# Depthwise convolution on sixteen 32x32 tiles of the array instead of four 64x64 tiles and VectorE

### What is the reference?

```python
h = conv(x, dw_w, 3x3, padding 1, one filter per channel)     # depthwise, x group-normalised
h = relu(bn1(h + dw_b))
h = where(max |h| over the channel's pixels < 4.0, 0, h)      # whole channels are pruned
h = conv(h, pw_w, 1x1)                                         # pointwise, 512 -> 512 channels
h = relu(bn2(h + pw_b))
h = where(max |h| over the channel's pixels < 0.001, 0, h)
return x + h
```

### What was edited?

- The depthwise convolution runs on sixteen 32x32 tiles of the array. A chunk is 8 rows, 512 pixels, of a tile of 128 channels, one PSUM bank; 32 chunks to an image. A product (one tap with one pair of parts) of a chunk is four matmuls with 32x32 diagonal weights, one for each quarter of the partitions. 27 products make a chunk: nine taps times three pairs of parts.
- Four chunks are in work at once, each started 6.75 products after the one before, and product by product their matmuls are interleaved, sixteen to a pack, 237 packs to an image. Chunk j writes the quarters of its channels turned by j mod 4, so that the four chunks use different tiles of the array. Nothing reads moved rows, and the moves by DMA are gone.
- VectorE does no tap. It makes the hidden layer's high part, with the maximum over the chunk accumulated; ScalarE does scale, shift and ReLU alone. Both run by chunks of 512; so does GpSimd's low part.
- As the channels of a chunk are turned, the scalars of the activation are turned by four small matmuls, the prune flags likewise, and the pointwise weights are held in four turned copies of an output tile: loaded by DMA per output tile (1 MB), masked by VectorE for the first output tile and by GpSimd for the other three.

```diff
-SIDE_TAPS = (0, 2, 3, 5, 6, 8)
-MID_TAP = 4
-SWAP_SLOTS = 3
+TAPS = 9
+PRODUCTS = 3 * TAPS
+LANES = 4
...
+    Q = P // LANES
+    CHUNKS = T * NC
+    LOW_FROM = 2 * TAPS
+
+    def start_of(c):
+
+        return (PRODUCTS * c + LANES - 1) // LANES
+
+    PACKS = start_of(CHUNKS - 1) + PRODUCTS
+    CHUNK_BANK = (4, 5, 0, 1, 3, 2)
...
+            def load_w(b, u):
+
+                dst = w_rot[u % 2].rearrange("p m t s c -> p m (t s c)")
+                for m in range(LANES):
+                    for first, end, shift in ((0, P - m * Q, m * Q), (P - m * Q, P, m * Q - P)):
+                        if first < end:
+                            sp.dma_start(dst[first:end, m, :],
+                                         w_dram[u, first + shift:end + shift, :]).then_inc(wl_in[u % 2], 16)
...
+                def hide_all(u):
+                    pool.wait_ge(wl_in[u % 2], nth(wl_in[u % 2], b, (u // 2 + 1) * (2 * LANES - 1)))
+                    if u == 1:
+                        pool.wait_ge(mask1_ok, nth(mask1_ok, b, 2))
+                    for m in range(LANES):
+                        v = w_rot[u % 2].rearrange("p m t s c -> p m t (s c)")[:, m]
+                        ins = pool.tensor_tensor(v, v, mask1[:, :, m].unsqueeze(2).to_broadcast([P, T, 2 * P]),
+                                                 ALU.mult)
+                    ins.then_inc(wp_ok, 1)
...
+                for c in range(CHUNKS):
+                    t, j = c // NC, c % NC
+                    pool.wait_ge(hhi_ok, nth(hhi_ok, b, c + 1))
+                    pool.tensor_tensor(hid[:, j, t, 1, :], work[:, c % 4, :], hid[:, j, t, 0, :],
+                                       ALU.subtract).then_inc(hlo_ok, 1)
+                    if c in (NC + 1, 2 * NC + 1):
+                        diagonals(t + 1)
...
+            def hidden(b, c):
+                t, j = c // NC, c % NC
+                if t == 0:
+                    act.wait_ge(edge_ok, nth(edge_ok, b, c + 1))
+                else:
+                    act.wait_ge(dwp_ok, nth(dwp_ok, b, c + 1))
+                if c >= 4:
+                    act.wait_ge(hlo_ok, nth(hlo_ok, b, c - 3))
+                act.activation(work[:, c % 4, :], banks[:, CHUNK_BANK[c % 6], :], ACT.Relu,
+                               bias=rot[:, j % LANES, T + t:T + t + 1],
+                               scale=rot[:, j % LANES, t:t + 1]).then_inc(h32_ok, 1)
+                for n in range(NQ - NR):
+                    if image_after(n) == c:
+                        image(b, n + NR)
...
+            def hidden_high(b, c):
+
+                t, j = c // NC, c % NC
+                dve.wait_ge(h32_ok, nth(h32_ok, b, c + 1))
+                dve.tensor_scalar(hid[:, j, t, 0, :], work[:, c % 4, :], 1.0, 0.0, ALU.mult, ALU.max,
+                                  accum_out=hov[:, t, j:j + 1]).then_inc(hhi_ok, 1)
+
+
+            def flags(b, t):
+                dve.wait_ge(hhi_ok, nth(hhi_ok, b, (t + 1) * NC))
+                dve.tensor_tensor(highest[:, t, :], hov[:, t, 0:LANES], hov[:, t, LANES:NC], ALU.max).then_inc(high_ok, 1)
+                dve.wait_ge(high_ok, nth(high_ok, b, t + 1))
+                dve.tensor_scalar(flag16[:, t], highest[:, t, :].unsqueeze(1).to_broadcast([P, 2, LANES]),
+                                  DW_THRESH, None, ALU.is_ge).then_inc(flag_ok, 1)
+
+
+            def masks(b, k):
+                dve.wait_ge(spread_ok, nth(spread_ok, b, k + 1))
+                tiles = slice(0, T - 1) if k == 0 else slice(T - 1, T)
+                dve.tensor_scalar(mask1[:, tiles, :], mask_ps[:, tiles, :], 0.5, None, ALU.is_gt).then_inc(mask1_ok, 1)
+                dve.wait_ge(mask1_ok, nth(mask1_ok, b, k + 1))
+
+
+            def hide(b, t):
+                dve.wait_ge(wl_in[0], nth(wl_in[0], b, 2 * LANES - 1))
+                for m in range(LANES):
+                    v = w_rot[0][:, m, t].rearrange("p s c -> p (s c)")
+                    ins = dve.tensor_scalar(v, v, mask1[:, t, m:m + 1], None, ALU.mult)
+                ins.then_inc(wv_ok, 1)
...
+                image_low(b, 3)
+                take_rot(b)
+
+                for n in range(NQ):
+                    if n < NR:
+                        lines(b, 2 * n)
+                    if n + 5 < NQ:
+                        add_x(b, n + 5)
+                    if n < NR:
+                        lines(b, 2 * n + 1)
+                    hidden_high(b, 2 * n)
+                    hidden_high(b, 2 * n + 1)
+                    if n % NR == NR - 1:
+                        flags(b, n // NR)
+                    if 0 < n and n + 3 < NQ:
+                        image_low(b, n + 3)
+                    if n == NQ - NR:
+                        masks(b, 0)
+                        for t in range(T - 1):
+                            hide(b, t)
+                masks(b, 1)
+                hide(b, T - 1)
...
+            def chunk_waits(b, c):
+                t, j = c // NC, c % NC
+                n = c // 2
                 if j == 0:
                     pe.wait_ge(diag_ok, nth(diag_ok, b, t + 1))
-                if n == 0:
+                if c == 0:
                     pe.wait_ge(x1_ok, nth(x1_ok, b, 1))
-                if n == 1:
-                    pe.wait_ge(c_var, nth(c_var, b, 1))
-                if n == 2:
+                    pe.wait_ge(zero_ok, nth(zero_ok, b, 1))
+                if c == 2:
                     pe.wait_ge(x1_ok, nth(x1_ok, b, 3))
-                if n >= 3:
-                    pe.wait_ge(h32_ok, nth(h32_ok, b, n - 2))
-                k_sw = n % SWAP_SLOTS
-                out = [banks[:, DW_BANK[n % 3] + h, :].rearrange("p (h w) -> p h w", w=WW) for h in range(2)]
-                here = SIDE_TAPS if MID_TAP in on_vector(n) else SIDE_TAPS + (MID_TAP,)
-                pe.wait_ge(ihi_ok, nth(ihi_ok, b, n + 1))
-                if n < NR:
-                    pe.wait_ge(zero_ok, nth(zero_ok, b, 1))
-                else:
-                    pe.wait_ge(rim_ok, nth(rim_ok, b, n - NR + 1))
-                pe.wait_ge(sw_hi[k_sw], 32 * swap_use(b, n))
-                for xs in range(2):
-                    if xs == 1 and n == 0:
-                        sum_moments()
-                        square_moments(b)
-                    if xs == 1 and n + NR < NQ:
-                        recon(b, n + NR)
-                    if xs == 1 and n == 0:
-                        group_moments(b)
-                    if xs == 1:
-                        pe.wait_ge(img_ok, nth(img_ok, b, n + 1))
-                        pe.wait_ge(sw_lo[k_sw], 32 * swap_use(b, n))
-                    for i, k in enumerate(here):
-                        dy, dx = k // 3, k % 3
-                        r = j * ROWS + dy
-                        for ws in range(2 - xs):
-                            first, end = i == 0 and ws + xs == 0, i == len(here) - 1 and xs == 1
-                            mm(out[1][0:H], diag[0:H, t % 2, ws, i, 0, :], img16[0:H, xs, r + HR:r + ROWS, dx:dx + WW],
-                               start=first, stop=end)
-                            mm(out[1][H:P], diag[0:H, t % 2, ws, i, 1, :], swap[0:H, k_sw, xs, dy:dy + HR, dx:dx + WW],
-                               start=first, stop=end)
-                            mm(out[0][0:H], diag[H:P, t % 2, ws, i, 1, :], swap[H:P, k_sw, xs, dy:dy + HR, dx:dx + WW],
-                               start=first, stop=end)
-                            ins = mm(out[0][H:P], diag[H:P, t % 2, ws, i, 0, :], img16[H:P, xs, r:r + HR, dx:dx + WW],
-                                     start=first, stop=end)
-                ins.then_inc(dwp_ok, 1)
+                if c == 5:
+                    pe.wait_ge(rot_ok, nth(rot_ok, b, 1))
...
+            def product(b, c, p):
+
+
+                t, j = c // NC, c % NC
+                if p == 0:
+                    chunk_waits(b, c)
+                if p == LOW_FROM and c % 2 == 0:
+                    pe.wait_ge(img_ok, nth(img_ok, b, c // 2 + 1))
+                xs = int(p >= LOW_FROM)
+                k, ws = (p - LOW_FROM, 0) if xs else (p // 2, p % 2)
+                dy, dx = k // 3, k % 3
+                for at in range(LANES):
+                    src, dst = (at + j) % LANES, at
+                    ins = mm(banks[dst * Q:(dst + 1) * Q, CHUNK_BANK[c % 6], :].rearrange("p (h w) -> p h w", w=WW),
+                             diag[src * Q:(src + 1) * Q, t % 2, ws, k, :],
+                             img16[src * Q:(src + 1) * Q, xs, j * HR + dy:(j + 1) * HR + dy, dx:dx + WW],
+                             start=(p == 0), stop=(p == PRODUCTS - 1))
+                if p == PRODUCTS - 1:
+                    ins.then_inc(dwp_ok, 1)
+
+
+            def depthwise(b):
+                for i in range(PACKS):
+                    for q in range(NR, NQ):
+                        if i == start_of(2 * q - 7):
+                            if q == NR:
+                                sum_moments()
+                                square_moments(b)
```

(127 more changed lines are left out.)

222 lines of the change are left out of this document (76 added, 146 removed).

### What did one profiled run look like?

How to read it: one execution, slowest core, us unless ns; L and a number is a source line. 1 busy time by engine, 2 the same in 40 slices (tenths; PEclk the granted TensorE clock), 3 DMA queues, 4 the chain that set the end, 5 groups by cost and what they waited for, 6 DMA issues and landing times.

```text
span 692.7 us, 16720 instructions; the slowest of 8 cores (687.6 to 692.7 us)
## 1 busy us (share of the span) xinstructions
PE 591.6 (85%) x7273; PEld 336.5 (49%) x7273; DVE 454.6 (66%) x692; ACT 364.9 (53%) x521; POOL 190.9 (28%) x134
## 2 busy tenths in 40 slices
PE   0344979989889999899967979899979999999993
PEld 0313864847444445344434774748444444444441
DVE  4789683626459999874668775445459999812333
ACT  0467452212319897757445943122325988775552
POOL 1442113232104674401220411332203665410000
PEclk9975999999989999999998999999989999999997
DMA  8800010002355632702616130000365542003333
GB/s 245 308 2 1 3 64 1 3 1 69 118 160 145 158 101 63 242 29 94 193 50 243 62 123 2 3 1 5 120 171 143 161 126 66 21 4 118 122 122 121
DMA packets 28410, 65.56 MB, mean 95 GB/s; under 512 B 5898, under 2 KB 14130, under 8 KB 26930
## 3 DMA queue, kind: packets, MB, share of 16 engines
q1 hardware_dynamic: 27760, 64.35, 30.5%
q10 hardware_dynamic: 578, 0.15, 0.1%
HBM read 35.82 MB, written 17.83 MB: 77 GB/s over the span
## 4 chain that ended last, share of the span: by engine, by line
PE 42%; DVE 41%; DMA 6%; issue 5%; ACT 5%; POOL 1%; SPq 0%; DVEq 0%; ACTq 0%
PE banks L1471 15%; DVE banks L1037 12%; PE banks L1298 9%; PE banks L1331 7%; DVE feat L969 5%; DVE feat L1065 4%; DVE pad L998 4%; PE banks L1338 3%; DVE bn_s L821 3%; PE banks L1314 2%; DVE small L844 2%; DMA pad<-x 2%; DMA y<-feat 2%; DMA att<-pad 1%; PE banks L1444 1%
## 5 line engine op out<-in xcount | busy, mean ns | idle before, releaser
L1471 PE MATMUL banks<-pix,w 128*128 128x512 f16 x768 | 172.5, 385 | 1.2 <-ACT work L659 0.7
L1444 PE MATMUL banks<-pad,diag 64*64 64x512 f16 x648 | 149.5, 385 | 7.5 <-DMA att<-pad 7.5
L1446 PE MATMUL banks<-att,diag 64*64 64x512 f16 x648 | 149.5, 385 | 0.0
L1448 PE MATMUL banks<-att,diag 64*64 64x512 f16 x648 | 149.5, 385 | 0.0
L1450 PE MATMUL banks<-pad,diag 64*64 64x512 f16 x648 | 149.5, 385 | 0.0
L1471 PEld LDWEIGHTS banks<-pix,w 128*128 128x128 f16 x768 | 75.5, 100 | 93.1 <-issue 6.3
L1444 PEld LDWEIGHTS banks<-pad,diag 64*64 64x64 f16 x648 | 68.0, 108 | 67.3 <-issue 17.0
L1037 DVE SCALAR_TENSOR_TENSOR banks<-feat,small,banks 128x1024 f32<-128x1024 f32 (+1 forms) x72 | 91.2, 1270 | 1.5
L558 POOL TENSOR_TENSOR pix<-work,pix 128x1024 f16<-128x1024 f32 x32 | 68.3, 2134 | 83.2 <-ACT pix L667 83.2
L677 ACT ACTIVATE att<-banks,c,i 128x512 f32<-128x512 f32 x64 | 49.2, 775 | 62.0 <-PE banks L1471 49.8
L1450 PEld LDWEIGHTS banks<-pad,diag 64*64 64x64 f16 x648 | 68.0, 108 | 5.9
(11 more groups left out here) (217 smaller groups left out, 1057.7 us busy)
## 6 DMA issues: line engine op xcount, KB each, us to landing
stage<-x SPq DMA_DIRECT2D x32, 512.0 KB, 5.2
y<-feat SPq DMA_DIRECT2D x64, 256.0 KB, 3.0
att<-pad SPq DMA_DIRECT2D x128, 82.5 KB, 2.5
pad<-x SPq DMA_DIRECT2D x3, 2048.0 KB, 12.4
stage<-x SPq DMA_DIRECT2D x2, 2048.0 KB, 10.6
stage<-x SPq DMA_DIRECT2D x2, 1024.0 KB, 8.6
att<-x SPq DMA_DIRECT2D x1, 2048.0 KB, 21.1
feat<-x SPq DMA_DIRECT2D x1, 2048.0 KB, 22.9
```

The lines of the kernel that those rows point to most:

```text
L1444: mm(out[1][0:H], diag[0:H, t % 2, ws, i, 0, :], img16[0:H, xs, r + HR:r + ROWS, dx:dx + WW], start=first, stop=end)
L1446: mm(out[1][H:P], diag[0:H, t % 2, ws, i, 1, :], swap[0:H, k_sw, xs, dy:dy + HR, dx:dx + WW], start=first, stop=end)
L1448: mm(out[0][0:H], diag[H:P, t % 2, ws, i, 1, :], swap[H:P, k_sw, xs, dy:dy + HR, dx:dx + WW], start=first, stop=end)
L1471: ins = mm(pw_ps[n], w16[:, t, ws, u * P:(u + 1) * P], hid[:, j, t, hs, :], start=(t == 0 and ws + hs == 0), stop=(t == T - 1 and ws == 1))
```

### How long did it take before?

| | before |
|---|---|
| median of 3 runs | 693.05 us (692.8 to 693.68) |
| the profiled execution / its span on the slowest core | 694.44 us / 692.7 us |
| TensorE matmul busy | 591.6 us (85%), 7273 matmuls |
| VectorE busy | 454.6 us (66%) |
| ScalarE busy | 364.9 us (53%) |
| GpSimd busy | 190.9 us (28%) |
| chain that ended last, by engine | TensorE 42%, VectorE 41%, DMA 6%, issue 5%, ScalarE 5% |
| largest lines of that chain | pointwise matmuls (L1471) 15%, taps on VectorE (L1037) 12% |
| mean granted TensorE clock, slowest core | 0.946 |

### Faster or slower?

The kernel now needs 8.0% more time.

The kernel after the change takes 749.87 us (median of four executions) against 693.37 us before: a ratio of 1.0797, 95% interval 1.0756 to 1.0838. It is 8% slower. One of the four executions had one die at a lower clock and stands outside the comparison; the other three took 746.08 to 749.93 us.

What follows compares the result with a forecast made beforehand. TensorE was to bind each depthwise stage at 61 us, plus 6 us: 67 instead of about 86. Two images save 41 us, 7 are given back: 693 - 41 + 7 = 659 us, 8 in 10 between 638 and 700.

Steps and rivals of the forecast that it cites:

- VectorE sets the pace before: Depthwise stages before the change: VectorE, with 85.19 us of work in 92 in the second, sets the pace; 1.27 us a tap.
- The stages last 88 and 92 us: The two depthwise stages of the kernel before the change were taken to last 88 and 92 us.
- VectorE will need 55 to 60 us: Depthwise stage after: without 36 taps (46 us), with 32 copies at 0.6 us, low parts and additions, VectorE needs 55 to 60 us.
- ScalarE 42, GpSimd 34 us: Depthwise stage after: ScalarE's activations and image copies take about 42 us, GpSimd's 32 subtractions of half 2.13 us take 34.
- Sixteen small tiles run side by side at 0.215 us a pack: Depthwise matmuls after: a pack of sixteen small-tile matmuls takes the same 0.215 us as a set of four 64x64 matmuls.
- So TensorE takes 237 packs in 51 us: Depthwise stage after: 864 products in 237 packs take TensorE 51 us, with 10 us of reconstruction 61 us, and TensorE binds.
- The other side: TensorE can't take 32 instructions in 0.215 us, at 27 ns a pair 745 us: Rival for the depthwise stage: a pack takes 0.43 us, the stage 102 + 10 us, kernel near 745 us; slower overall given 0.19.
- Filling, turned scalars and slack cost 6 us: Depthwise stage after: filling, waiting for turned scalars and narrow slack before the next tile's image add some 6 us, giving 67.
- Masking of the turned weights is mostly hidden: Pointwise weights: VectorE's masking, about 4 us, mostly under partial chunks; GpSimd's 8.5 us per output tile hidden under 20 of matmuls.

### Why was the prediction wrong?

**The main cause.** TensorE ran out of instructions. They come by DMA in blocks of 256 (128 matmuls with their weight loads), one in about 3.7 us with quiet DMA queues, and 5.3 to 5.6 us apart while 2 MB of x were loaded. The change raised the depthwise matmuls of an image from 1296 to 3456, so each stage with its other matmuls needs 27.6 blocks and took 115.4 and 112.8 us, where it had taken 86.1 us. In the first TensorE stood idle for 32.7 us with no engine's result missing, nearly all of it at the edges of blocks. Four times the instructions for the same columns in the kernel before made its stages 169.4 and 161.9 us and the kernel 841.55 us; half of the depthwise matmuls left out of the kernel after made it 684.99 us; half of the columns left out, with all the instructions, left it at 749.09 us. Below, a set is four matmuls on 64x64 tiles, a pack sixteen on 32x32 tiles, each matmul with its weight load.

Point by point:

- *VectorE sets the pace before.* Not for the matmuls. The chain through that stage did run over VectorE's taps, additions and low parts, its last tap ended 7 us after the last matmul (286.6 against 279.5 us), and with the taps gone its work fell from 80 and 85 us to 66 and 67. But the 86.1 us of the matmuls were TensorE's own: in no place did it wait for VectorE, and its one wait, 3.5 us for rows moved by DMA, lay before the first of them. Of the 323 distances between sets in the first image 300 are about 0.22 us (65.3 us together), eleven of 1.18 us hold a reconstruction (13.0), one of 3.3 us holds the sums for the normalisation and the twelfth reconstruction, and the first eleven ran at the lower clock, 0.4 us each (4.5). Both engines were near full, as these windows of the kernel before show (length, busy us of TensorE, weight loads, VectorE, ScalarE, GpSimd, clock, share of DMA, GB/s); so taking the taps away could shorten the stage only as far as TensorE's own work got shorter.

```profile
193.00:197.40 4.40, 4.40 (x44) 2.25 (x48) 0.17 (x1) 0.55 (x1) 0.00 (x0) 0.51 0.87 244
201.30:279.10 77.80, 77.80 (x1284) 37.39 (x1284) 76.61 (x96) 62.28 (x83) 41.82 (x22) 1.00 0.48 122
```

- *The stages last 88 and 92 us.* From its first to its last matmul either took 86.1 us. The second window began 4 us after the stage's first matmul and ended 10 us after its last.
- *VectorE will need 55 to 60 us.* It took 66 and 67, so this was too low by 6 to 12 us. A high part with its maximum took 0.68 us, not 0.6, and reading its maximum 0.08 more; fifteen low parts and fourteen additions of x fell into the first stage, not twelve and eleven; and flags and masks took 6.9 us there. It did not bind.
- *ScalarE 42, GpSimd 34 us.* ScalarE 44, right. GpSimd 47 to 48: a subtraction of 512 elements took 1.43 us on average, not half of 2.13. Neither bound.
- *Sixteen small tiles run side by side at 0.215 us a pack.* Right inside a burst. The Trainium skill, page "TensorEngine Tiling (Array Packing)", section "Tiling Modes", says that different tiles can execute loads and matmuls in parallel; the bursts agree.
- *So TensorE takes 237 packs in 51 us.* This is the step that failed: the packs of a stage were put at 51 us and the supply of their instructions at nothing, so that a stage would take 67 us; with TensorE idle for 32.7 and 31.8 us between blocks the stages took 115.4 and 112.8 us. The 0.215 us between two sets is a rate for an engine that has its instructions at hand. The eight instructions of a set in 0.215 us use up a block of 256 in 6.9 us, well over the 3.7 us that it takes to come; the 32 of a pack use it up in 1.7 us. The rate of sixteen tiles was taken from rows with four without asking what supplies it, though the page before did list the instruction queue, with 57 packets and 0.93 MB.
- *The other side: TensorE can't take 32 instructions in 0.215 us, at 27 ns a pair 745 us.* This is what happened, at nearly that size: 115.4 us over 3533 pairs is 33 ns a pair in the mean, 29 ns in quiet stretches. The mechanism named was the pace of taking them, but within a burst they are taken at full pace; it is their arrival that is slow. A slower kernel had been given 0.19, and the range ended at 700.
- *Filling, turned scalars and slack cost 6 us.* Too low even without the shortage. With half of the matmuls the stages still took 83.2 and 80.7 us against the forecast 67: 5.5 us of waits for the additions of x and 2.7 for the flags in the second, and a clock of 0.94 in the mean. That kernel took 684.99 us against 693.16, in one execution. So without the shortage the change might have made the kernel some 1% faster, not 5%; half of the convolution was left out there, so this is an estimate.
- *Masking of the turned weights is mostly hidden.* In the first image it is, with a wait of 1.3 us. In the second TensorE waited 6.2 us for it, most of the 7.4 us by which the end grew. The small matmuls for the masks stand behind the partial pointwise chunks in TensorE's order, and the four multiplies by VectorE then run while GpSimd masks the next output tile.

That last reading rests on two views of the kernel after, the timeline of GpSimd and VectorE's masking line from 655 to 662 us (minimum, median, maximum ns):

```profile
655.64 7.51 POOL L538 TENSOR_TENSOR work<-work,mask 128x1024 f16<-128x1024 f16 x4 [7.45 <-DVE mask L1062]
```

```profile
L1070 DVE TENSOR_SCALAR w<-w,mask x4: 286/1930/1936, 655.5 to 659.4; 128x256 f16<-128x256 f16 x4
```

Here all but the first of the four take 1.93 us, the time of one GpSimd multiply. In the first image of the same execution the same four ran while GpSimd stood idle, and took 0.28 us each:

```profile
L1070 DVE TENSOR_SCALAR w<-w,mask x4: 281/282/286, 313.2 to 313.8; 128x256 f16<-128x256 f16 x4
```

```profile
321.15 0.55 POOL L511 TENSOR_TENSOR small<-small 128x1 f32<-128x1 f32 x1 [15.29 <-DVE small L859]
```

So it is GpSimd's multiplies beside them that go with the sevenfold time. The Trainium skill, page "SBUF — State Buffer", section "Who interferes with whom", says that only the port pair that the two engines share makes engines contend, and that it is an exclusive lock; the trace fits that. No run moved GpSimd's multiplies alone, so that the port is the cause is argued and not shown.

Left open: what the 3.7 us between blocks consist of, of which the transfer is 1.2, and why TensorE has so few blocks in hand. Nothing was tried that changes how far ahead they are requested.

### What carries over to other kernels?

Count TensorE's instructions, not its columns alone. A matmul with its load costs two, and a stretch that uses up 256 instructions faster than about 3.7 us (29 ns for each pair) was bound by their arrival here; while 2 MB were loaded a block took up to half as long again. Splitting the array into smaller tiles multiplies the instructions for the same time of the array: four 64x64 tiles of 512 columns (54 ns a pair) stayed on the safe side, sixteen 32x32 tiles (13 ns a pair) did not, nor did four 64x64 tiles of 128 columns. In a profile the mark of it is idle time of TensorE put down to issue, between bursts of 128 matmuls, with no engine full. And an engine that leads the chain need not be the one that sets a stage's length: look at whether the engine in question ever waited for it.

### What did the runs show of the hardware that was not expected?

- Instructions of TensorE come in blocks of 256. Bursts of 128 matmuls started 3.73, 3.83 and 3.73 us apart with 512 columns, and 3.73 and 3.84 us apart with 256. At the full clock the block's work took 2.14 us with 512 columns and 1.60 with 256, and the distance was 3.84 and 3.85 us.
- The transfer of a block keeps one DMA engine for about 1.2 us of the 3.7, with the other queues idle. Under a load of 2 MB the distance rose to 5.6 and 5.3 us.
- Sixteen 32x32 tiles with 512 columns each run at 0.22 us a pack, inside a burst: the time of one set of four 64x64 tiles.
- With half of the columns, and TensorE idle 40.5 us of 115.8, the mean granted clock was 0.75 against 0.96 with all of them. A burst of 128 half matmuls took 1.6 us at a granted 1.00 and 2.3 us at 0.50.
- VectorE's multiply of 128x256 float16 took 0.28 us with GpSimd idle and 1.93 us beside GpSimd's multiplies of 128x1024.
